# The causal stage of a fused two-layer block: score maxima ahead of value evictions, and the routing work of earlier batches at other places

### What does this kernel compute?

```python
def _L1_attn_ref(X, Wq, bq, Wk, bk, Wv, bv):
    Q = jnp.einsum('nsd,ed->nse', X, Wq) + bq
    K = jnp.einsum('nsd,ed->nse', X, Wk) + bk
    V = jnp.einsum('nsd,ed->nse', X, Wv) + bv
    scores = jnp.einsum('nqd,nkd->nqk', Q, K) / scale
    causal = jnp.triu(jnp.ones((S, S), dtype=bool), k=1)
    scores = jnp.where(causal, -jnp.inf, scores)
    weights = jax.nn.softmax(scores, axis=-1)
    return jnp.einsum('nqk,nkd->nqd', weights, V)

def _L1_ffn_ref(x, wg, we):              # E = 128, D = 256, C = 64
    xt = x.reshape(-1, d)
    logits = xt @ wg
    gates = jax.nn.softmax(logits, axis=-1)
    e1 = jnp.argmax(gates, axis=-1)
    mask1 = jax.nn.one_hot(e1, E, dtype=logits.dtype)
    logits2 = jnp.where(mask1 > 0, -jnp.inf, logits)
    e2 = jnp.argmax(logits2, axis=-1)
    mask2 = jax.nn.one_hot(e2, E, dtype=logits.dtype)
    ...
    loc1 = jnp.take_along_axis(jnp.cumsum(mask1, axis=0), e1[:, None], 1)[:, 0].astype(jnp.int32) - 1
    counts1 = mask1.sum(axis=0)
    loc2 = (jnp.take_along_axis(jnp.cumsum(mask2, axis=0), e2[:, None], 1)[:, 0] + counts1[e2]).astype(jnp.int32) - 1
    ...
    buf = buf.at[idx1].add(xt * v1[:, None])
    buf = buf.at[idx2].add(xt * v2[:, None])
    yb = jnp.einsum('ecd,edf->ecf', buf.reshape(E, C, d), we).reshape(E * C, d)
    y = (g1 * v1)[:, None] * yb[idx1] + (g2 * v2)[:, None] * yb[idx2]
    return y.reshape(B, S, d)

h = h + _L1_attn_ref(_layernorm(h, axis=-1), ...)
h = h + _L1_ffn_ref(_layernorm(h, axis=-1), ...)
```

### What does the change do?

TensorE projects three of the five value tiles, then the first two score rows, then the other two value tiles. VectorE takes the maxima of those two rows ahead of the value evictions. In batch 2's turn the choice of batch 0 is spread over three rows, with other banks, and its count moves from row 1 to row 3. In the last turn batch 2's rows are turned and its logits made two tiles a row, its one-hots and its count come inside the turn, and its `rank` stands ahead of the last batch's rows in `two_experts`. ScalarE normalises the routed rows (`rows5`) inside the next turn and no longer ahead of it.

```diff
@@ -486,6 +486,12 @@
         def scaled_state(q):
             return bc[:, q % SLOTS, 1, 0:S]
 
+        def choice_banks(b):
+            return (7, 1, 3) if b == 2 else (1, 3, 7)
+
+        LAST_BANK = (5, 3, 5, 3, 5)
+        LAST_TILES = {0: (0,), 1: (1, 2), 2: (3, 4)}
+
         def rank_banks(part):
             return (3, 4) if part else (0, 1)
 
@@ -1203,11 +1209,15 @@
                             logits(NT * (b - 1) - 1, 3)
                     if b:
                         pe.wait_ge(dve_h4, NT * b)
-                    for i in range(NT):
+                    project_values(range(3))
+
+                def project_values(tiles):
+                    for i in tiles:
                         for c in range(KC):
                             m = nc.tensor.matmul(ps[:, 5 + i // 2, D * (i % 2):D * (i % 2 + 1)], xT4[:, c, P * i:P * (i + 1)],
                                                  w4[:, c, 2 * D:3 * D], start=(c == 0), stop=(c == KC - 1))
-                    m.then_inc(pe_v4, 1)
+                    if NT - 1 in tiles:
+                        m.then_inc(pe_v4, 1)
 
                 def attend(b):
                     last = b == NB - 1
@@ -1216,13 +1226,21 @@
                         if i >= 2:
                             pe.wait_ge(act_p4, NT * b + i - 1)
                         if i == QT and b >= 2:
-                            pe.wait_ge(dve_rank5, 3 * (b - 1))
+                            pe.wait_ge(dve_rank5, 3 * (b - 1) - (1 if b == 2 else 0))
                         for lo, hi in ((0, min(P * (i + 1), S)), (S, P * (i + 1))):
                             for c in range(KC):
                                 if hi > lo:
                                     m = nc.tensor.matmul(ps[:, 2 * (i % 2) + lo // S, 0:hi - lo], QK4[:, c, P * i:P * (i + 1)],
                                                          QK4[:, 2 + c, lo:hi], start=(c == 0), stop=(c == KC - 1))
                         m.then_inc(pe_s4, 1)
+
+                    def last_turns(tiles):
+                        for t in tiles:
+                            if t == 1:
+                                pe.wait_ge(dve_rank5, 3 * (b - 1))
+                            elif t >= 2:
+                                pe.wait_ge(dve_lg5, NT * (b - 1) + t - 1)
+                            turn_row(NT * (b - 1) + t, LAST_BANK[t])
 
                     def row_turn(i):
                         if i in (1, 2):
@@ -1237,10 +1255,11 @@
                     pe.wait_ge(dve_qk4, b + 1)
                     scores(0)
                     scores(1)
+                    project_values(range(3, NT))
                     if b >= 2:
                         pe.wait_ge(dve_v4, b + 1)
                         for part in range(3):
-                            rank(b - 2, (1, 3, 7), part)
+                            rank(b - 2, choice_banks(b), part)
                     for i in range(NT):
 
                         pe.wait_ge(act_p4, NT * b + i + 1)
@@ -1249,7 +1268,7 @@
                         else:
                             pe.wait_ge(dve_pt4, NT * b + i)
                         if i == QT and b:
-                            pe.wait_ge(dve_lg5, NT * (b - 1) + 3)
+                            pe.wait_ge(dve_lg5, NT * (b - 1) + (NT if last else 3))
                         for j in range(i + 1):
                             m = nc.tensor.transpose(ps[:, 4 + j // QT, P * (j % QT):P * (j % QT + 1)],
                                                     P4[:, i % 2, P * j:P * (j + 1)], ident[:, :])
@@ -1258,7 +1277,10 @@
                             scores(i + 2)
                         elif i == NT - 1 and not last:
                             turned(b + 1)
-                        if b and i:
+                        if last:
+                            for t in LAST_TILES.get(i - 1, ()):
+                                logits(NT * (b - 1) + t, LAST_BANK[t])
+                        elif b and i:
                             logits(NT * (b - 1) + i - 1, 5 if i - 1 < 3 else 3)
                         if i == 0:
                             pe.wait_ge(dve_v4, b + 1)
@@ -1266,12 +1288,14 @@
                         if i >= 2:
                             pe.wait_ge(dve_h4, NT * b + i - 1)
                         if i == 1 and b >= 2:
-                            pe.wait_ge(dve_rank5, 3 * (b - 1))
+                            pe.wait_ge(dve_rank5, 3 * (b - 1) - (2 if b == 2 else 0))
                         for j in range(i + 1):
                             m = nc.tensor.matmul(ps[:, 6 + i % 2, 0:D], PT4[:, i % 2, j, :], V4[:, j, :],
                                                  start=(j == 0), stop=(j == i))
                         m.then_inc(pe_pv4, 1)
-                        if b:
+                        if last:
+                            last_turns(LAST_TILES.get(i, ()))
+                        elif b:
                             row_turn(i)
                 pe.wait_ge(w4_in, 16 * N_W4)
                 turned(0)
@@ -1283,17 +1307,16 @@
 
             def two_experts():
                 b = NB - 1
-                logits(NT * b - 1, 3)
                 pe.wait_ge(dve_h4, G)
                 homes = (0, 2, 4, 6, 0)
+                for part in range(3):
+                    rank(b - 1, (1, 5, 7), part)
                 for i in range(NT):
                     if i == QT:
                         pe.wait_ge(dve_lg5, NT * b + 1)
                     turn_row(NT * b + i, homes[i])
                     if i:
                         logits(NT * b + i - 1, homes[i - 1])
-                    if 1 <= i <= 3:
-                        rank(b - 1, (1, 5, 7), i - 1)
                 logits(G - 1, homes[NT - 1])
                 rank(b, (3, 1, 5), 0)
                 pe.wait_ge(dve_rank5, 3 * (b - 1) + 1)
@@ -1652,13 +1675,21 @@
                                              accum_out=rs4[:, i:i + 1]).then_inc(act_p4, 1)
                         if not last:
                             rows(b + 1, i)
-                        if b and i >= 2:
+                        if b:
+                            for t in ((0, 1), (2, 3), (4,))[i] if i < 3 else ():
+                                rows5(NT * (b - 1) + t)
+                        if last:
+                            for t in LAST_TILES.get(i - 2, ()):
+                                turned5(NT * (b - 1) + t, LAST_BANK[t])
+                        elif b and i >= 2:
                             turned5(NT * (b - 1) + i - 2, 5)
-                    if b:
+                        if b >= 2 and i == 2:
+                            sums5(b - 2)
+                    if b and not last:
                         turned5(NT * (b - 1) + 3, 3)
                     if not last:
                         turned(b + 1)
-                    if b:
+                    if b and not last:
                         turned5(NT * b - 1, 3)
                 entry_deviations(0)
                 for i in range(NT):
@@ -1670,11 +1701,6 @@
                     if b + 2 < NB:
                         entry_deviations(b + 2)
                     deviations(b)
-                    if b + 1 < NB:
-                        for i in range(NT):
-                            rows5(NT * b + i)
-                        if b:
-                            sums5(b - 1)
 
             def two_experts():
                 b = NB - 1
@@ -2303,6 +2329,8 @@
                     for t in range(4):
                         v = nc.vector.tensor_scalar(QK4[:, t, S:LT], ps[:, 4, P * t:P * (t + 1)], bqk4[:, t:t + 1], None, ALU.add)
                     v.then_inc(dve_qk4, 1)
+                    maxima(b, 0)
+                    maxima(b, 1)
                     if b + 1 < NB:
                         route_scales(b + 1, NB)
                     if b:
@@ -2315,19 +2343,18 @@
                         v = nc.vector.tensor_tensor(V4[:, i, :], ps[:, 5 + i // 2, D * (i % 2):D * (i % 2 + 1)], bv4[:, :], ALU.add)
                     v.then_inc(dve_v4, 1)
 
+                def maxima(b, i):
+
+                    dve.wait_ge(pe_s4, NT * b + i + 1)
+                    row = ps[:, 2 * (i % 2):2 * (i % 2) + 2, :].rearrange("p b s -> p (b s)")
+                    nc.vector.tensor_tensor(row[:, P * i:P * (i + 1)], row[:, P * i:P * (i + 1)], mask4[:, :],
+                                            ALU.add).then_inc(dve_mask4, 1)
+                    dve.wait_ge(dve_mask4, 2 * (NT * b + i) + 1)
+                    nc.vector.tensor_reduce(nm4[:, i:i + 1], row[:, 0:P * (i + 1)], AX.X, ALU.max).then_inc(dve_mask4, 1)
+                    dve.wait_ge(dve_mask4, 2 * (NT * b + i) + 2)
+                    nc.vector.tensor_scalar(nm4[:, i:i + 1], nm4[:, i:i + 1], -float(D) ** -0.5, None, ALU.mult).then_inc(dve_nm4, 1)
+
                 def attend(b):
-                    def maxima(i):
-
-                        dve.wait_ge(pe_s4, NT * b + i + 1)
-                        row = ps[:, 2 * (i % 2):2 * (i % 2) + 2, :].rearrange("p b s -> p (b s)")
```

(54 more changed lines are left out.)

### Where does the old version spend its time?

One profiled execution on the slowest core, in us unless ns is written; L12 is line 12 of the kernel. 1 busy time (PEld: TensorE's weight loads), 2 busy tenths in 40 slices (PEclk: granted clock), 3 DMA queues, 4 the chain that ended last, 5 costly groups with the idle time before them and its releaser, 6 DMA issues. The chain is left out here.

```text
span 1138.6 us, 14862 instructions
## 1 busy us (share of the span) xinstructions
PE 913.1 (80%) x4814; PEld 514.6 (45%) x4815; DVE 743.1 (65%) x1335; ACT 470.6 (41%) x903; POOL 206.1 (18%) x248
## 2 busy tenths in 40 slices
PE   7999979888797897875699469996788897539980
PEld 2323432344323443233466359996466575314440
DVE  4903679998999989999789701111467767823325
ACT  1175248760196601963778224342123331302220
POOL 1000001110011100111000523322000213346660
PEclk9999988987788978986799679999799898759995
DMA  3099526974068740687665166664401400239957
GB/s 107 9 318 276 168 76 170 230 161 141 1 178 205 174 128 0 168 208 164 170 230 164 62 195 202 197 199 151 189 1 43 193 12 15 80 107 387 402 195 271
DMA packets 75406, 180.77 MB, mean 159 GB/s; under 512 B 12155, under 2 KB 48718, under 8 KB 72657
## 3 DMA queue, kind: packets, MB, share of 16 engines
q1 hardware_dynamic: 60944, 143.28, 38.4%
q0 software_dynamic: 14400, 36.71, 14.8%
HBM read 120.05 MB, written 43.69 MB: 144 GB/s over the span
## 5 line engine op out<-in xcount | busy, mean ns | idle before, releaser
L1805 DVE TENSOR_REDUCE mxn<-ps 128x2 f32<-128x1024 f32 x128 | 150.0, 1220 | 68.9 <-PE ps L747 68.9
L1858 DVE TENSOR_TENSOR_SCAN hst<-dA,dBu 128x1180 f32<-128x1180 f32 x64 | 167.1, 2611 | 0.9 <-PE ps L875 0.5
L1404 ACT ACTIVATE Ph<-ps 128x1024 f32<-128x1024 f32 x128 | 124.5, 1062 | 36.1 <-PE ps L844 32.4
L747 PE MATMUL ps<-Kh,Qh 32*128 32x512 f32 x512 | 117.9, 715 | 13.8 <-DVE mxn L1805 11.4
L844 PE MATMUL ps<-Qh,Kh 32*128 32x512 f32 x512 | 114.6, 715 | 6.2 <-ACT Ph L1404 5.9
L1847 DVE TENSOR_TENSOR dBu<-dtu,bc 128x1180 f32<-128x1180 f32 x64 | 88.3, 1384 | 9.2 <-DMA bc<-bc_dram 7.9
L1742 POOL DMA_DIRECT2D yS<-hC x24 | 20.8, 866 | 389.9 <-DVE hC L1866 389.9
L2160 DVE TENSOR_TENSOR yo<-ps,b2r 128x256 f32<-128x256 f32 x32 | 13.6, 425 | 107.0 <-PE ps L1122 107.0
L858 PE MATMUL ps<-Ph,Vh 128*32 128x512 f32 x512 | 72.6, 641 | 5.0 <-ACT OT L1408 2.9
L1323 PE MATMUL ps<-ring,xgT 128*64 128x256 f32 x512 | 71.0, 400 | 0.1
L2417 DVE COPY yo<-ps 128x256 f32<-128x256 f32 x64 | 27.2, 425 | 66.4 <-PE ps L1323 66.4
(11 more groups left out here) (270 smaller groups left out, 1510.9 us busy)
## 6 DMA issues: line engine op xcount, KB each, us to landing
ring<-in_we SPq DMA_DIRECT2D x16, 2048.0 KB, 13.7
bc<-bc_dram SPq DMA_DIRECT2D x48, 590.0 KB, 5.9
W<-in_w SPq DMA_DIRECT2D x46, 512.0 KB, 3.9
yS<-hC POOLq DMA_DIRECT2D x24, 590.0 KB, 7.1
yodd<-hC POOLq DMA_DIRECT2D x24, 590.0 KB, 7.2
xs_dram<-zeros SPq DMA_DIRECT2D x1, 8224.0 KB, 46.8
xg<-xs_dram SPq DMA_DIRECT2D x16, 514.0 KB, 10.8
ys_dram<-zeros SPq DMA_DIRECT2D x1, 5120.0 KB, 50.5
```

The costliest lines, as they stand in the source:

```text
L747: m = nc.tensor.matmul(ps[:, banks.start + hh % 2, :], Qh[HR * hh:HR * (hh + 1), hg, P * i:P * (i + 1)], Kh[HR * hh:HR * (hh + 1), hg, :], ...
L1404: nc.scalar.activation(Ph[:, n % 2, 2 * g:2 * g + 2, :], ps[:, turned_banks(b, 2 * n + g), :], ACT.Exp, scale=float(HD) ** -0.5).then_inc( ...
L1805: nc.vector.tensor_reduce(slots32(mxn[:, hg % 2, i, :])[:, 2 * g:2 * g + 2, HD], ps[:, score_banks(b, 2 * u + g), :], AX.X, ALU.max, negat ...
L1858: nc.vector.tensor_tensor_scan(hst[:, k % 2, :, :].rearrange("p c t -> p (c t)"), dA[:, k % 2, :, :].rearrange("p c t -> p (c t)"), dBu[:, ...
```

### How fast was the old version?

| what | before |
|---|---|
| times of three runs | 1142.32, 1142.3, 1136.15 us |
| time of the profiled execution | 1140.81 us |
| its span | 1138.6 us |
| TensorE busy | 913.1 us (80%) |
| VectorE busy | 743.1 us (65%) |
| ScalarE busy | 470.6 us (41%) |
| GpSimd busy | 206.1 us (18%) |
| mean granted TensorE clock | 0.876 of full |

### What was predicted before the run?

VectorE was taken to set the pace in batches 2 and 3, with GpSimd's serial stores behind the last batch. Minus 2, plus 6, minus 3 made about plus 1 us on runs of 1136 to 1142 us: 1142 us, between 1133 and 1149.

### Did it help?

Run time stayed within half a per cent, up by 0.5%.

| | before | changed |
|---|---|---|
| median of 33 runs | 1139.31 us (1134.47 to 1144.81) | 1146.04 us (1137.77 to 1149.86) |
| ratio to before | | 1.005, 95% interval 1.0036 to 1.0064 |
| span of the profiled execution | 1138.6 us | 1145.4 us |
| PE busy | 913.1 us | 920.7 us |
| DVE busy | 743.1 us | 743.1 us |

The change makes the kernel slower by 0.5%, some 5.7 us (4.1 to 7.3 us by the interval). The ratios on record are not the quotients of the medians, which here would be 1.0059, or 6.7 us; where this text sets one kernel against another it goes by the ratios. VectorE does the same work in the same busy time; TensorE is busy 7.6 us longer with the same 4814 matmuls. Single runs differ by more than the effect: in the profiled runs of this study the causal stage's first value tiles start anywhere from 810.2 to 818.2 us, behind code that the change doesn't touch.

What follows compares the result with a forecast made beforehand.

Steps and rivals of the forecast that it cites:

- Batches 0 and 1 gain about 1 us each: Causal stage, batches 0 and 1: no rank stands there, so maxima ahead of value evictions should gain about 1 us each.
- In batches 2 and 3 the rank comes 3 us later, by maxima ahead of the evictions and a wait for the scores: Causal stage, batches 2 and 3: rank waits for value evictions, later by 1.6 us of maxima and an estimated 1.5 us.
- these two batches cost 6 us: Causal stage, batches 2 and 3: plus 3 us in each, with the spread choice about zero, plus 6 us together.
- Spreading batch 0's choice brings about zero: Batch 2's turn: a 4.00 us wait goes, but the choice's third part and count (2.32 us) return ahead of later copies.
- Moving batch 2's one-hots and count is a shift, and its stores save 3 us: Last turn: VectorE's work only shifts; batch 2's stores no longer follow three tiles of logits and best-two, some 3 us saved.
- The other side, 1133 us if the shifts hide in VectorE's waits: If shifts hide in VectorE's waits for TensorE, batch 2's stores begin some 10 us earlier: 1133 us; over 1% faster, chance 0.08.

### Why was the prediction right or wrong?

The kernel became slower by 0.5% (ratio 1.005, interval 1.0036 to 1.0064; medians 1139.31 and 1146.04 us). The main cause is the new order of value tiles, scores and maxima in batches 2 and 3, where a rank (the matmuls that count places) waits for the value evictions: with the old order back in those two batches alone, and the rest of the change kept, the ratio fell to 0.998, about 8 us less, and with the new order as the only part of the change, besides ScalarE's moved rows, it was 1.0069.

The prediction said 1142 us, within 1133 to 1149 us, on a kernel then known from three runs of 1136 to 1142 us, and a chance of 0.86 for within 1%. The time lies in the range and within 1%. But its sum of plus 1 us was too small: the loss is 5.7 us and clear of the noise, and its point forecast no loss at all. That the point is only 4 us off owes something to luck, as the three early runs had a median of 1142.3 us, 3 us above that of all 33. One reading was off too: the longest wait of TensorE in batches 2 and 3 of the kernel before was not the 4.00 us behind batch 0's choice but 4.31 us in batch 3, behind batch 1's.

Its steps, each with what was measured; the stretches come from one trace of each kernel:

- **Batches 0 and 1 gain about 1 us each.** They gained 1.5 and 1.0 us. There is no rank there, and their first transposes come 1.9 us earlier.
- **In batches 2 and 3 the rank comes 3 us later, by maxima ahead of the evictions and a wait for the scores.** This step was right: the rank started 3.06 and 3.05 us later, in batch 2 with a new wait of 1.25 us and maxima of 1.7 us. VectorE finished the values late since it works its list in order; the Trainium skill, "TensorE: Matmul & The Clock Gate", "Architectural detail: the array is 16× 32×32, not 1× 128×128", calls its queue strict FIFO, and the trace agrees: values ready at 889.0 us were taken at 890.95 us, behind the choice of two experts a token and the one-hots.
- **So these two batches cost 6 us. This is the term that was mis-sized.** The new order cost 8.5 us there (with ScalarE's moved rows as all else that was changed: 4.7 and 3.8 us) to 9.9 us (taken back out of the whole change: 4.2 and 5.7 us). The prediction left out what the 3.7 us of idle TensorE do to its clock: behind them the granted clock was 0.66 and 0.57, the rank took 3.0 and 4.9 us for 1.9 and 2.5 us, and so the first transposes came 4.15 and 5.4 us later and not 3. With matmuls of no use in the wait the clock stayed at 1.00 and the ranks were at 1.9 and 2.5 us, with 1.2 and 2.6 us less for the batches in that trace; the timed ratio of 1.0055 (1.0034 to 1.0076) doesn't confirm a gain of that size in the whole. With the rank moved behind the first transposes the two batches were 3.2 and 2.9 us shorter and the ratio 1.0022 (0.9998 to 1.0046).
- **Spreading batch 0's choice brings about zero.** This too was sized too low: it cost 1.4 to 1.7 us in batch 2, in two pairs of traces that differ in it alone. One wait of 4.00 us became three of 1.12, 2.65 and 2.14 us, because VectorE's work moved ahead of copies for which TensorE hadn't waited before.
- **Moving batch 2's one-hots and count is a shift, and its stores save 3 us.** The traces show the shift and not the saving: with batch 2's routing in the last turn at its new places the turn is 5.4 us longer and the stretch behind it 5.6 us shorter, a balance of 0.2 us, and 0.0 us in a second pair. The last product waited 4.28 us for its copy and then took 4.11 us for 2.43 us. The ratios of the same two pairs, 1.0075 against 1.005 and 1.0069 against 1.003, would be a saving of 2.8 and 4.4 us, but their intervals overlap. Whether the 3 us came stays open.
- **The other side, 1133 us if the shifts hide in VectorE's waits.** They didn't: batch 2's stores were to begin some 10 us earlier and began at 986.20 us, for 981.36 us; counted from the stage's first value tiles (815.04 and 818.24 us) that is 8.0 us later.

With the measured terms the traces' sum is minus 2.5, plus 8.5 to 9.9, plus 1.4 to 1.7, minus 0.2 us, that is 7 to 9 us, and the traces of the pair differ by 8.9 us in the stage. The timed runs say 4.1 to 7.3 us. The two agree only roughly: each stage was traced once, and batch 3's length varies by up to 1.8 us for equal code. A saving in the last turn as the ratios have it would close the gap, but no trace shows it.

### What carries over to other kernels?

Work that is taken ahead of other work on one engine helps only if its reader isn't itself behind the work that it displaced: here the maxima were ready at 888.3 us, and the transposes that needed them stood behind a rank that waited for the displaced value evictions until 892.75 us. The same order gained 1.0 to 1.5 us in the batches without a rank and lost 4 to 6 us in the batches with one, so such a change is to be judged for each turn of a loop and not once for all of them. Work that is moved out of one long wait lands in front of other waits; add up the waits of both engines over the whole turn, and look at the granted clock behind each new wait of TensorE. Here the rank behind such a wait took 1.1 and 2.4 us longer, though with the wait filled the timed kernel was no faster.

### What did the runs show of the hardware?

- The drop in the granted clock came late. In the changed kernel the stretch with the wait of 3.74 us shows 1.00, and the first matmuls behind it are still at their full pace (0.27 us for one); from 893.5 us on equal ones take 0.42 us. In batch 3 the stretch with the wait of 3.59 us shows 0.90, and the slow ones begin right behind it.
- With matmuls of no use in the wait, 3.22 us in all, and 0.68 and 0.53 us of it left behind them, the clock stayed at 1.00 in both batches. But the last product of that kernel, far behind them and after a wait of 4.28 us as in the changed kernel, took 4.63 us (4.11 us in the changed kernel): filling one wait did nothing for a later one.
- The length of a wait alone doesn't tell whether slow matmuls follow. With the rank moved behind the first transposes it waited 2.34 us in batch 2 and ran at a granted 1.00, and it waited 2.19 us in batch 3 and ran at 0.55.
